# v products as six matmuls of 32 patches, on 128 partitions, with one copy per round

### What is the reference?

```python
def fsas(x, hid_w, hid_b, dw_w, dw_b, ln_w, ln_b, out_w, out_b):
    hidden = conv1x1(x, hid_w, hid_b)                 # 48 -> 144 channels
    dw = depthwise_conv3x3(hidden, dw_w, 'SAME') + dw_b
    q, k, v = jnp.split(dw, 3, axis=1)                # 48 channels each
    qf = jnp.fft.rfft2(patch(q))                      # patches of 8 x 8 pixels
    kf = jnp.fft.rfft2(patch(k))
    out = jnp.fft.irfft2(qf * kf, s=(8, 8))
    out = channel_layernorm(out, ln_w, ln_b)
    return conv1x1(v * out, out_w, out_b)
```

### What does the change do?

A v product of one channel had 64 patches as moving columns and 64 pixels as output rows, three matmuls, on partitions 0 to 63; a round of 16 channels filled two banks, and ScalarE copied the even and odd patch pairs to partitions 0 to 63 and 64 to 127 of `vpix` with two activations. Now the 64 patches of a channel are two sets of 32 (the pairs in turn); one set's product goes to output partitions 0 to 63 and the other's to 64 to 127, so a channel has six matmuls of 32 moving columns, alternating between the two halves, each with its own weight load of the same 64 table columns. A round fills one bank on 128 partitions, and one activation copies it. Semaphore counts and the order of blocks are as before.

```diff
                     for c in range(VB):
                         ch = r * VB + c
-                        last = split_product(banks[0:PX, r % 2 * 2 + c // 8, c % 8 * PW:(c % 8 + 1) * PW], ch,
-                                             slice(2 * NSPEC, NG), 2 * NF + ch)
+                        for n, (g, h) in enumerate(((0, 1), (0, 0), (1, 0))):
+                            for s in range(2):
+                                last = nc.tensor.matmul(
+                                    banks[PX * s:PX * (s + 1), r % 2 * 2, c * NPAIR:(c + 1) * NPAIR],
+                                    G[g][:, ch, 2 * NSPEC:NG],
+                                    hidden[h][:, 2 * NF + ch, :].rearrange("p (m s h) -> p s m h", s=2, h=2)[:, s, :, :],
+                                    start=n == 0, stop=n == 2)
                     last.then_inc(v_mm, 1)
...
                 def copy_v(k, r):
                     after(act, v_mm, 3 * k + r + 1)
                     after(act, y_dve, NCH * k)
-                    for s in range(2):
-                        last = nc.scalar.activation(by_patch(vpix[PX * s:PX * (s + 1), :, r * VB:(r + 1) * VB]),
-                                                    from_bank(banks[0:PX, r % 2 * 2:r % 2 * 2 + 2, :]
-                                                              .rearrange("p b n -> p (b n)"), s),
-                                                    ACT.Copy, scale=1 / SPEC_SCALE)
-                    last.then_inc(v_act, 1)
+                    nc.scalar.activation(vpix[:, :, r * VB:(r + 1) * VB],
+                                         banks[:, r % 2 * 2, :].rearrange("p (c i) -> p i c", c=VB),
+                                         ACT.Copy, scale=1 / SPEC_SCALE).then_inc(v_act, 1)
```

### What did one profiled run look like?

One profiled execution on the slowest core, in us unless ns is written; L12 is line 12 of the kernel. 1 busy time (PEld: TensorE's weight loads), 2 busy tenths in 40 slices (PEclk: granted clock), 3 DMA queues, 4 the chain that ended last, 5 costly groups with the idle time before them and its releaser, 6 DMA issues.

```text
span 13062.8 us, 447980 instructions
## 1 busy us (share of the span) xinstructions
PE 10027.7 (77%) x177420; PEld 7017.5 (54%) x177420; DVE 9675.9 (74%) x16014; ACT 6776.4 (52%) x11762; POOL 5515.0 (42%) x4371
## 2 busy tenths in 40 slices
PE   2107777777588888887888888788888878888888
PEld 2104444434366666665666666566666656666665
DVE  7875555555478888886888888688888867888887
ACT  1002222222266666665666666566666656666665
POOL 0000000000155666654555556465656645555665
PEclk9998888888799999998999999899999989999999
DMA  7851111111155555544555555455555545555554
GB/s 298 319 218 54 54 53 53 54 53 53 47 86 92 92 92 94 94 87 83 92 92 94 93 92 92 73 92 92 92 92 94 93 80 88 91 96 94 92 92 87
DMA packets 1552065, 1267.58 MB, mean 97 GB/s; under 512 B 41437, under 2 KB 1467864, under 8 KB 1535448
## 3 DMA queue, kind: packets, MB, share of 16 engines
q1 hardware_dynamic: 1551748, 1264.51, 45.8%
q10 hardware_dynamic: 200, 1.29, 0.0%
HBM read 930.10 MB, written 335.54 MB: 97 GB/s over the span
## 4 chain that ended last, share of the span: by engine, by line
PE 33%; DVE 18%; issue 10%; ACT 5%; POOL 3%; DMA 2%; SPq 1%; DVEq 1%; ACTq 0%; POOLq 0%
PE banks L1152 18%; DVE hidden_lo L1369 5%; PE banks L1187 5%; PE banks L1212 4%; PE banks L1144 4%; ACT hidden_hi L1274 4%; DVE ot L1364 3%; DVE prod L1376 3%; DVE var L1347 2%; DVE u_sum L1338 2%; DVE d L1342 2%; POOL band L1006 2%; DMA xa<-in_x_dram 2%; ACT kspec L1280 1%; PE banks L1201 1%
## 5 line engine op out<-in xcount | busy, mean ns | idle before, releaser
L1152 PE MATMUL banks<-hidden_lo,G_hi 101*128 101x64 f16 x36864 | 3551.8, 195 | 592.7 <-DVE hidden_lo L1369 352.6
L1152 PEld LDWEIGHTS banks<-hidden_lo,G_hi 101*128 101x128 f16 x36864 | 3356.8, 103 | 1070.4 <-DVE hidden_lo L1369 559.6
L1152 PE MATMUL banks<-hidden_hi,G_lo 101*128 101x64 f16 x36864 | 3537.6, 195 | 14.9 <-issue 14.9
L1152 PE MATMUL banks<-hidden_hi,G_hi 101*128 101x64 f16 x36864 | 3536.2, 195 | 0.0
L1152 PEld LDWEIGHTS banks<-hidden_hi,G_hi 101*128 101x128 f16 x36864 | 3363.9, 103 | 163.9 <-issue 163.9
L1152 PEld LDWEIGHTS banks<-hidden_hi,G_lo 101*128 101x128 f16 x36864 | 3363.4, 103 | 2.5 <-issue 2.5
L1369 DVE SCALAR_TENSOR_TENSOR hidden_lo<-banks,hidden_hi 100x576 f16<-100x576 f32 x4096 | 3020.3, 753 | 391.6 <-ACT hidden_hi L1274 380.2
L1274 ACT ACTIVATE hidden_hi<-banks 100x576 f16<-100x576 f32 x4096 | 2577.5, 649 | 775.5 <-PE banks L1144 770.8
L1006 POOL TENSOR_SCALAR band<-raw,in_a_cur 113x258 f32<-113x258 f32 x2560 | 2347.1, 940 | 241.5 <-DMA raw<-in_x_dram 123.7
L1144 PE MATMUL banks<-hid_cur_hi,wins_lo 49*128 49x144 f16 x16384 | 1726.7, 229 | 641.3 <-DVE d L1342 278.0
L1030 POOL TENSOR_SCALAR xa<-xa,a_cur,c_cur 128x2048 f32<-128x2048 f32 x256 | 525.1, 2051 | 3551.4 <-DMA xa<-in_x_dram 3551.4
(11 more groups left out here) (202 smaller groups left out, 17889.4 us busy)
## 6 DMA issues: line engine op xcount, KB each, us to landing
xs<-in_x_dram SPq DMA_DIRECT2D x128, 2048.0 KB, 7.4
xa<-in_x_dram SPq DMA_DIRECT2D x512, 512.0 KB, 9.2
out_dram<-ot SPq DMA_DIRECT2D x512, 512.0 KB, 6.1
raw<-in_x_dram SPq DMA_DIRECT2D x496, 481.9 KB, 7.2
mixed<-local_scratch SPq DMA_DIRECT2D x512, 128.0 KB, 8.5
local_scratch<-y SPq DMA_DIRECT2D x192, 204.0 KB
xl<-in_x_dram SPq DMA_DIRECT2D x128, 216.0 KB
local_scratch<-y SPq DMA_DIRECT2D x128, 206.0 KB
```

Of the source, the lines that this page charges most:

```text
L1152: last = nc.tensor.matmul(to, G[g][:, ch, columns], hidden[h][:, o, :], start=n == 0, stop=n == 2)
```

### How long did it take before?

| | |
|---|---|
| median of 3 runs | 13051.52 us (13051.22 to 13052.03) |
| the profiled execution's own time | 13064.68 us |
| span of its profile | 13062.8 us, mean granted TensorE clock 0.953 |
| TensorE matmul busy | 10027.7 us (77%), 177420 instructions recorded |
| TensorE weight load busy | 7017.5 us (54%) |
| VectorE busy | 9675.9 us (74%) |
| ScalarE busy | 6776.4 us (52%) |
| GpSimd busy | 5515.0 us (42%) |
| chain of waits, by engine | PE 33%, DVE 18%, issue 10%, ACT 5% |

### What was expected?

The prediction took TensorE to bound the v stage. About +1040 us for the extra weight load and matmul pairs, with the shorter copy worth about nothing, gave 14090 us, range 13500 to 14280.

### Faster or slower?

Run time went up by 24.1%.

The kernel with the change takes 16197.27 us (median of 4, 16194.82 to 16201.74), the kernel before beside it 13051.78 us (13051.22 to 13052.72): ratio 1.241, 95% interval 1.2389 to 1.2432. It is slower by 3145.5 us.

The account below looks back on a forecast made before the run.

Parts of the forecast that it names:

- TensorE bounds the v stage: V rounds: 48 matmuls run without a gap at 31.7 ns each; TensorE gains or losses reach the row's end, three times a row.
- The shorter copy: ScalarE's copy of v, two activations taking 1.19 us a round, is off the bounding path; halving them is worth about nothing.
- A weight load with its matmul keeps a pace of about 30 ns: V products: 96 pairs per round for 48, at about 30 ns each, cost +1040 us over the run.
- The floor of 31 ns: TensorE: no row shows a weight load with its matmul paced under about 31 ns; at 31.7 ns, +1170 us.
- the side by side case: V products: array halves work together, 15.5 ns or less per product, for 13000 us; faster by over 0.2% had chance 0.09.
- The number of instructions: Row loop's body on TensorE: the forecast counted 96 pairs per round for 48 but gave no term for fetching instructions.

Follow-up runs that it names:

- run 244: Not a follow-up run: the words count passes of the row loop's body, 244 in all, 61 for each of 4 images; no separate time belongs to them.

### Why was the prediction right or wrong?

The prediction, 14090 us and slower, had the direction right by luck, and the time and the mechanism wrong: the kernel took 16197.27 us, above the upper end of 14280.

**The main cause.** The row loop's body on TensorE grew from 660 to 804 matmuls (each with its weight load; 144 per row more by the counts, 214284 less 177420 over 256 rows), and its instructions are then fetched anew in every pass. The instruction queue moved 2280 packets for 100. From 4000 to 5000 us, within one image, it moved 185 packets for none. TensorE stands for "issue" 849 times ahead of the s1 and inside the v products, 2.6 us at a time in the mean and 5.9 at most, 2190 us in all. With the change in two of the three rounds (96 matmuls more) it moved 112 packets and the kernel took 13098.7 us; with the old form of the products issued twice (144 more) it moved 2280 and took 16457.98 us; with the change in full and 48 matmuls taken out elsewhere, 112 packets and 13332.41 us. The step lies between 96 and 144 more, and it is the length of the body, not the form of the matmuls, that passes it. Over the loop's 244 passes (61 for each of 4 images) the 2180 packets more are about 9 per pass.

The Trainium skill, in "Runtime: NRT & Kernel Launch", section "Instruction fetch mechanics", says that an engine's instruction memory is refilled in blocks of 16 KiB or 256 instructions, that TensorE's holds 128 KiB or 2048 instructions, and that a taken branch to a target outside the current two blocks forces a fetch before execution goes on. The trace agrees with the block (37.36 MB in 2280 packets is 16.4 KB each) and with fetches in every pass of a long body. It does not agree with two blocks for TensorE: the body before, 660 matmuls and 660 weight loads, is by the Trainium skill's 256 instructions per block an estimate of over five blocks, and it ran from 4000 to 5000 us without a packet. Whether the step lies at 2048 instructions is open: 804 matmuls and 804 weight loads are 1608, and the other instructions of the body are not in the trace.

**The second half of the loss is the clock.** The mean granted clock fell from 0.953 to 0.809, between its two levels of 2.4 and 1.2 GHz. In one row it is 1.00 up to a gap of 3.74 us and 0.58 behind it, and the step of the v products goes from 32 to 53 ns. TensorE's busy time rose by 1591.6 us while its array work, at the clock of before, did not rise: in the kernel with two changed rounds, 96 matmuls per row more took 10020.0 us busy for 10027.7. So of 3131.1 us, about half is standing still and half is slower work at the lower clock. The Trainium skill, "TensorE: Matmul & The Clock Gate", Part 1, says that the throttled state is the default and that activity releases it; the trace agrees in this row, with 1.00 in busy work and 0.58 behind a gap.

**The new form has a smaller cost of its own, through the clock.** With the third terms of s1, q and k left out, so that nothing is fetched again, the kernel with the change took 13652.92 us and the kernel before, shortened alike, 13264.12 us. The 389 us lie in the v rounds (1.55 us per row, 397 us in all): where a row enters them at half clock, the old form has the full clock back in its second round, and the new one stayed at 0.50 through 11.20 us of unbroken work in the row looked at. How much of the 3145.5 us this is was not measured apart.

Point by point:

- *TensorE bounds the v stage, and what a round gains or loses lands in the row's end.* Right of the kernel before. The 2190 us of gaps went into the row for the most part: TensorE's time without matmuls rose by 1539.5 us, as the gaps took the place of other waits (that for the centring fell from 278.0 to 11.2 us, that for the spectral products from 228.3 to 52.5).
- *The shorter copy is worth nothing.* Right: ScalarE's copy went from 1.19 to 0.60 us per round, and with two rounds changed and nothing fetched again the kernel took 1.0023 times the time of before, so no gain is to be seen.
- *A weight load with its matmul keeps a pace of about 30 ns, so that 96 of them take 1.04 ms more over the run.* This is the step that failed. The two halves of the array load and multiply side by side: at full clock a pair of matmuls of 32 columns starts every 32 ns, 16 ns each. The term is 0 and not +1040 us: with 96 matmuls more per row TensorE was busy for 10020.0 us as against 10027.7. The floor of 31 ns was read from the old v products of 64 columns and from s1, which gets two matmuls of 144 columns through in 60 to 70 ns; neither could show what 32 columns on alternating halves do. Nor was it the least in the trace of before: the q products, with twice the weight columns and 64 moving columns, start every 29 ns (28 of them from 7999.81 to 8000.60 us). The prediction named the side by side case, and its estimate of a step of 15.5 ns or less came close to the measured 16; its 13000 us was not reached even with two rounds changed and nothing fetched again, 13098.7 us.
- *The number of instructions.* It was put at nothing, without a reason, and it is the second step that failed: 144 matmuls and as many weight loads more, in a loop body that is run 244 times, cost most of the 3145.5 us. The direction came out right only through this and the lower clock, neither of which the prediction had, and so by luck.

The Trainium skill, "TensorE: Matmul & The Clock Gate", Part 3, says that small matmuls whose outputs lie in different column groups run at the same time; the trace agrees, for pairs that each bring a weight load of their own.

### What carries over to other kernels?

Before adding instructions to a loop body, count them on the engine concerned and look at the instruction queue's row on the page: a count that stays near that of the program's length means that the body is kept, and one that grows with the passes means that it is fetched every time, which here cost most of 3.1 ms, in one jump and not in proportion. Splitting a product with 64 output rows over the two halves of the array was free on TensorE at full clock (1.49 us for a round in either form), and the copy out of PSUM took half as long, 0.60 for 1.19 us; the copy did not bind here, so a gain where it does was not measured. At half clock the split was not free: 389 us in the shorter body, where the clock came back later. A gap in TensorE's work has to be priced twice, as itself and as the half clock behind it.

### What did the runs show of the hardware that was not expected?

- Two matmuls of 32 columns on the two halves of the array, each with its weight load, start together every 32 ns at full clock; one of 64 columns with the same weights takes 31.7 ns alone.
- The same work in the two forms does not bring the clock back alike. In 124 of 256 rows the kernel with the change in the shorter body took more than 3 us from the second copy of v to the third, its control in 5 of 256; in one such row TensorE was busy for 11.20 us on end at a granted clock of 0.50.
- Less work made the kernel slower: with 160 matmuls per row left out of s1, q and k the kernel before took 13264.12 us for 13062.83 (ratio 1.0148, 1.0126 to 1.0171), at a mean granted clock of 0.869 for 0.953.
- From 96 to 144 matmuls more in the body the time steps from 1.0023 to 1.241 times that of before. Where between them the step lies was not tried.
